# First dense stage of a graph network: 512-row groups, one normalization step for three, bias sums in PSUM

## What was changed

Groups have 512 nodes (4 rows per partition; 97 full groups and a rest), and the steps are written out, without a loop. Both sums with biases are made in PSUM by TensorE: an identity matmul adds x, a matmul over three bf16 parts of the bias adds the bias, and for y the product with W1 lands in the same bank. GpSimd keeps only the indirect transfers. The statistics of three normalizations (of three different groups) are put in one tile, and variance, root, reciprocal and shift are computed for the three at once; mean and variance are put together by hand from the two halves that the statistics instruction leaves. Records come in ten chunks of 1,250 edges with two buffers, and VectorE's part of a chunk is spread over three steps, between `first_combine` and `first_vector`. The diff, cut (the removed lines are in the listing above; the arithmetic of the records is the same, in `record_degrees`, `record_links` and `record_rest`):

```diff
+        b3 = s.sb("b3", [1, (HEADS + 2) * D])
+        b3p = [s.sb(f"b3p{n}", [1, (HEADS + 2) * D], BF16) for n in range(3)]
...
+            nc.vector.tensor_tensor(b3[:, (HEADS + 1) * D:], b3[:, (HEADS + 1) * D:], b3[:, HEADS * D:(HEADS + 1) * D], ALU.add)
+            nc.vector.memset(K.eps[:], EPS)
+            v.drain()
...
+LT = 4
+KR = 10
+XSLOTS, RSLOTS = 4, 5
+REC_FIRST, REC_EVERY = 5, 9
...
+def record_gathers(nc, gp, s, R, K, r):
+    gp.wait_ge(s.rec_idx, 2)
+    if r >= 2:
+        gp.wait_ge(s.rec_made, r - 1)
+    for n in range(2):
+        for t in range(KR):
+            nc.gpsimd.indirect_dma_start(R.inf[r % 2][:, n, t, :], None, K.info[:, :],
+                                         bass.IndirectOffsetOnAxis(ap=R.idx[:, n, r * KR + t:r * KR + t + 1], axis=0)
+                                         ).then_inc(s.by_name[f"rec_info{r % 2}"], 16)
...
+def record_step(n, part):
+    r, at = divmod(n - REC_FIRST, REC_EVERY)
+    return r if at == part and n >= REC_FIRST else None
...
+def first_sync(sp, s, F, K, groups, n):
+    if n < len(groups):
+        c, (at, q) = n, groups[n]
+        if c >= XSLOTS:
+            sp.wait_ge(s.s_y, c - XSLOTS + 1)
+        sp.dma_start(F.x[c % XSLOTS][0:q], tile_rows(K.x, at, q)).then_inc(s.ld[c % XSLOTS], 16)
+    if 0 <= n - 7 < len(groups):
+        c, (at, q) = n - 7, groups[n - 7]
+        sp.wait_ge(s.s_row, c + 1)
+        sp.dma_start(tile_rows(K.rows, at, q), F.row[c % RSLOTS][0:q]).then_inc(s.st[c % RSLOTS], 16)
...
+def first_tensor(nc, pe, s, F, K, groups, n):
+    NG = len(groups)
+    if n + 1 < NG:
+        c, (at, q) = n + 1, groups[n + 1]
+        pe.wait_ge(s.ld[c % XSLOTS], 16 * (c // XSLOTS) + 16)
+        if c >= 2:
+            pe.wait_ge(s.s_h1, c - 1)
+        nc.tensor.matmul(F.xa[c % 2][0:q], K.ident[0:q, 0:q], F.x[c % XSLOTS][0:q], start=True, stop=False)
+        nc.tensor.matmul(F.xa[c % 2][0:q], K.onesb[0:3, 0:q], K.b3s[:, HEADS:HEADS + 1, :].to_broadcast((3, LT, D)),
+                         start=False, stop=True).then_inc(s.s_xa, 1)
+    if 0 <= n - 1 < NG:
+        c, (at, q) = n - 1, groups[n - 1]
+        pe.wait_ge(s.s_h1, c + 1)
+        if c:
+            pe.wait_ge(s.s_c1, c)
+        for t in range(LT):
+            last = nc.tensor.transpose(F.t1[:, t, 0:q], F.h1[0:q, t, :], K.ident[0:q, 0:q])
+        last.then_inc(s.s_t1, 1)
+    if 0 <= n - 4 < NG:
+        c, (at, q) = n - 4, groups[n - 4]
+        pe.wait_ge(s.s_h3, c + 1)
+        if c:
+            pe.wait_ge(s.s_c3, c)
+        for t in range(LT):
+            last = nc.tensor.transpose(F.t3[:, t, 0:q], F.row[c % RSLOTS][0:q, t, D:2 * D], K.ident[0:q, 0:q])
+        last.then_inc(s.s_t3, 1)
+    if 0 <= n - 1 < NG:
+        c, (at, q) = n - 1, groups[n - 1]
+        if c >= 2:
+            pe.wait_ge(s.s_x3, c - 1)
+        nc.tensor.matmul(F.y[c % 2][0:q], K.ident[0:q, 0:q], F.x[c % XSLOTS][0:q], start=True, stop=False)
+        pe.wait_ge(s.s_c1, c + 1)
+        for t in range(LT):
+            nc.tensor.matmul(F.y[c % 2][0:q, t, :], F.ht1[:, t, 0:q], K.w1[:], start=False, stop=False)
+        nc.tensor.matmul(F.y[c % 2][0:q], K.onesb[0:3, 0:q], K.b3s[:, HEADS + 1:HEADS + 2, :].to_broadcast((3, LT, D)),
+                         start=False, stop=True).then_inc(s.s_y, 1)
+    if 0 <= n - 4 < NG:
+        c, (at, q) = n - 4, groups[n - 4]
+        pe.wait_ge(s.s_c3, c + 1)
+        if c:
+            pe.wait_ge(s.s_row, c)
+        for t in range(LT):
+            last = nc.tensor.matmul(F.g[0:q, t, :], F.ht3[:, t, 0:q], K.wd[:], start=True, stop=True)
+        last.then_inc(s.s_g, 1)
...
+def first_scaled(n, groups):
+    parts = [k for k, lag in enumerate((0, 2, 3)) if 0 <= n - lag < len(groups)]
+    if not parts:
+        return None
+    q = max(groups[n - (0, 2, 3)[k]][1] for k in parts)
+    return slice(parts[0] * LT, (parts[-1] + 1) * LT), q
...
+def first_scalar(nc, act, s, F, K, groups, n):
+    NG = len(groups)
+    if 0 <= n - 1 < NG:
+        c, (at, q) = n - 1, groups[n - 1]
+        act.wait_ge(s.s_t1, c + 1)
+        if c:
+            act.wait_ge(s.s_y, c)
+        nc.scalar.copy(F.ht1[:, :, 0:q], F.t1[:, :, 0:q]).then_inc(s.s_c1, 1)
+    if 0 <= n - 4 < NG:
+        c, (at, q) = n - 4, groups[n - 4]
+        act.wait_ge(s.s_t3, c + 1)
+        if c:
+            act.wait_ge(s.s_g, c)
+        nc.scalar.copy(F.ht3[:, :, 0:q], F.t3[:, :, 0:q]).then_inc(s.s_c3, 1)
+    if part := first_scaled(n, groups):
+        k, q = part
+        act.wait_ge(s.s_stat, n + 1)
+        nc.scalar.activation(F.sd[0:q, k], F.var[0:q, k], ACT.Sqrt, bias=K.eps[0:q, :], scale=1.0 / D).then_inc(s.s_sd, 1)
+        act.wait_ge(s.s_sc, n + 1)
+    if 0 <= n - 2 < NG:
+        c, (at, q) = n - 2, groups[n - 2]
+        if c:
+            act.wait_ge(s.s_x3, c)
+        for t in range(LT):
+            nc.scalar.activation(F.h2[0:q, t, :], F.y[c % 2][0:q, t, :], ACT.Relu, bias=F.shift[0:q, LT + t:LT + t + 1],
+                                 scale=F.rstd[0:q, LT + t:LT + t + 1])
+        nc.scalar.drain().then_inc(s.s_h2, 1)
+    if n < NG:
+        c, (at, q) = n, groups[n]
+        if c:
+            act.wait_ge(s.s_t1, c)
+        for t in range(LT):
+            nc.scalar.activation(F.h1[0:q, t, :], F.xa[c % 2][0:q, t, :], ACT.Relu, bias=F.shift[0:q, t:t + 1],
+                                 scale=F.rstd[0:q, t:t + 1])
+        nc.scalar.drain().then_inc(s.s_h1, 1)
+    if 0 <= n - 3 < NG:
+        c, (at, q) = n - 3, groups[n - 3]
+        row = F.row[c % RSLOTS]
+        for t in range(LT):
+            nc.scalar.activation(row[0:q, t, D:2 * D], row[0:q, t, 0:D], ACT.Relu,
+                                 bias=F.shift[0:q, 2 * LT + t:2 * LT + t + 1],
+                                 scale=F.rstd[0:q, 2 * LT + t:2 * LT + t + 1])
+        nc.scalar.drain().then_inc(s.s_h3, 1)
...
+def first_combine(nc, v, s, F, K, groups, n):
+    NG = len(groups)
+    if part := first_scaled(n, groups):
+        k, q = part
+        st = F.st[0:q, k]
+        nc.vector.tensor_tensor(F.diff[0:q, k], st[:, :, 1], st[:, :, 4], ALU.subtract)
+        nc.vector.tensor_tensor(F.var[0:q, k], st[:, :, 2], st[:, :, 5], ALU.add)
+        nc.vector.tensor_tensor(F.mean2[0:q, k], st[:, :, 1], st[:, :, 4], ALU.add)
+        v.drain()
+        nc.vector.tensor_tensor(F.diff[0:q, k], F.diff[0:q, k], F.diff[0:q, k], ALU.mult)
+        v.drain()
+        nc.vector.scalar_tensor_tensor(out=F.var[0:q, k], in0=F.diff[0:q, k], scalar=D / 4.0, in1=F.var[0:q, k],
+                                       op0=ALU.mult, op1=ALU.add)
+        nc.vector.drain().then_inc(s.s_stat, 1)
+    if 0 <= n - 4 < NG:
+        c, (at, q) = n - 4, groups[n - 4]
+        v.wait_ge(s.s_g, c + 1)
+        nc.vector.tensor_tensor(F.row[c % RSLOTS][0:q, :, 2 * D:ROW], F.g[0:q],
+                                K.bdrow[0:q, :].unsqueeze(1).to_broadcast((q, LT, HEADS)), ALU.add)
+        nc.vector.drain().then_inc(s.s_row, 1)
...
+def first_stats(nc, F, src, q, k):
+    for t in range(LT):
+        nc.vector.bn_stats(F.st[0:q, k * LT + t, :], src[0:q, t, 0:D])
...
+def first_vector(nc, v, s, F, K, groups, n):
+    NG = len(groups)
+    if part := first_scaled(n, groups):
+        k, q = part
+        v.wait_ge(s.s_sd, n + 1)
+        nc.vector.reciprocal(F.rstd[0:q, k], F.sd[0:q, k])
+        v.drain()
+        nc.vector.scalar_tensor_tensor(out=F.shift[0:q, k], in0=F.mean2[0:q, k], scalar=-0.5, in1=F.rstd[0:q, k],
+                                       op0=ALU.mult, op1=ALU.mult)
+        nc.vector.drain().then_inc(s.s_sc, 1)
+    if n + 1 < NG:
+        c, (at, q) = n + 1, groups[n + 1]
+        v.wait_ge(s.s_xa, c + 1)
+        first_stats(nc, F, F.xa[c % 2], q, 0)
+    if 0 <= n - 1 < NG:
+        c, (at, q) = n - 1, groups[n - 1]
+        v.wait_ge(s.s_y, c + 1)
+        first_stats(nc, F, F.y[c % 2], q, 1)
+    if 0 <= n - 2 < NG:
+        c, (at, q) = n - 2, groups[n - 2]
+        row = F.row[c % RSLOTS]
+        v.wait_ge(s.s_h2, c + 1)
+        if c >= RSLOTS:
+            v.wait_ge(s.st[c % RSLOTS], 16 * (c // RSLOTS))
+        nc.vector.scalar_tensor_tensor(out=row[0:q, :, 0:D], in0=F.h2[0:q], scalar=0.25, in1=F.y[c % 2][0:q],
+                                       op0=ALU.mult, op1=ALU.add).then_inc(s.s_x3, 1)
+        v.drain()
+        first_stats(nc, F, row, q, 2)
+    v.drain()
...
+    groups = node_groups(K)
+    NG, NR = len(groups), K.NT // KR
+    with phase(nc, "first", FIRST_NAMES + REC_NAMES, ["ld", "st"], RSLOTS) as (block, s):
+        F = first_bufs(s)
+        R = record_bufs(s, K)
...
+            record_gathers(nc, gp, s, R, K, 0)
+            for r in range(NR):
+                if r + 1 < NR:
+                    record_gathers(nc, gp, s, R, K, r + 1)
+                record_scatters(nc, gp, s, R, K, r)
+            for u in range(2):
+                gp.wait_ge(s.by_name[f"rec_sent{u}"], len(range(u, NR, 2)) * (16 * 2 * KR))
...
+            for n, k in enumerate(("src", "dst")):
```

(261 more changed lines are left out.)

119 lines of the change are left out of this document (7 added, 112 removed).

## What the kernel has to compute

```python
h = relu(layernorm(x));   x = x + L0(h)      # no edge: x + b2
h = relu(layernorm(x));   x = x + (h @ W1) + b1   # graph convolution, self loop alone
h = relu(layernorm(x));   x = x + h / 4           # mean of hops: only the node itself
h = relu(layernorm(x));   x = x + L3(h)      # gate = softmax(h @ W_dict + b_dict), 8 heads of h @ W[k]
```

## The kernel as it stood

| quantity | value |
|---|---|
| median of 3 runs | 5776.49 us (5775.02 to 5787.75) |
| the profiled execution: its time, its span | 5791.19 us, 5789.6 us |
| busy over the span: TensorE, its weight loads | 3257.7 us (56%), 1827.7 us (32%) |
| busy: VectorE, ScalarE, GpSimd | 3969.6 us (69%), 2258.6 us (39%), 2594.8 us (45%) |
| first stage, 1100 to 1200 us, busy of 100: TensorE, VectorE, ScalarE, GpSimd | 46.88, 80.76, 53.03, 59.03 |
| first stage, granted TensorE clock | 0.50 |
| first transpose of the first and of the last group's h1 | 427.2 us, 1588.8 us |

### Its profile

How to read it: one execution, slowest core, us unless ns; L and a number is a source line. 1 busy time by engine, 2 the same in 40 slices (tenths; PEclk the granted TensorE clock), 3 DMA queues, 4 the chain that set the end, 5 groups by cost and what they waited for, 6 DMA issues and landing times. The chain is left out here.

```text
span 5789.6 us, 64167 instructions
## 1 busy us (share of the span) xinstructions
PE 3257.7 (56%) x11069; PEld 1827.7 (32%) x11069; DVE 3969.6 (69%) x13588; ACT 2258.6 (39%) x4509; POOL 2594.8 (45%) x2150
## 2 busy tenths in 40 slices
PE   4764444444437647758221443332322299999998
PEld 1224443434414424424111442222222223333332
DVE  6988888888837676778545554434544378888888
ACT  2335555555537744425254121001323234444443
POOL 3546665666526625344231536777888700000000
PEclk9985555555557768879555555555555599999999
DMA  2002222222223312222464873334333222222221
GB/s 98 0 20 58 75 67 73 67 67 74 67 59 84 86 43 57 49 41 58 95 168 117 200 173 68 75 76 87 75 80 81 74 71 73 69 69 69 72 71 47
DMA packets 646979, 442.23 MB, mean 76 GB/s; under 512 B 279420, under 2 KB 588775, under 8 KB 646491
## 3 DMA queue, kind: packets, MB, share of 16 engines
q1 hardware_dynamic: 367097, 248.63, 15.1%
q0 software_dynamic: 134272, 121.82, 10.5%
q10 hardware_dynamic: 145475, 70.43, 4.6%
HBM read 233.73 MB, written 210.61 MB: 77 GB/s over the span
## 5 line engine op out<-in xcount | busy, mean ns | idle before, releaser
L1941 PE MATMUL last_ps_z<-k_w,last_at 128*128 128x512 f32 (+1 forms) x1580 | 881.6, 640 | 0.0
L1996 DVE SCALAR_TENSOR_TENSOR last_res<-last_z,last_gate,last_res 128x128 f32<-128x128 f32 x2765 | 775.1, 346 | 47.9 <-issue 5.6
L1964 ACT ACTIVATE last_z<-last_ps_z 128x1024 f32<-128x1024 f32 (+1 forms) x395 | 404.8, 1025 | 664.2 <-PE last_ps_z L1942 664.2
L1916 POOL DMA_DIRECT2D out<-last_res x79 | 42.7, 541 | 1109.1 <-DVEq L1999 1109.1
L743 POOL DMA_INDIRECT gat_g<-gat_out,gat_rec x200 | 252.6, 1263 | 405.5 <-DMA gat_rec<-records_d 322.6
L1848 PE MATMUL first_ps_t<-k_ident,first_row 128*128 128x128 f32 (+1 forms) x395 | 104.3, 429 | 490.7 <-ACTq L1805 490.7
L743 POOL DMA_INDIRECT gat_g<-in_x,gat_rec x200 | 259.8, 1299 | 230.7 <-issue 208.6
L1942 PE MATMUL last_ps_z<-k_b3s,k_onesb 3*128 3x512 bf16 (+1 forms) x790 | 304.2, 385 | 0.0
L1357 POOL DMA_INDIRECT hop_g<-hop,hop_rec x200 | 253.4, 1267 | 90.6 <-issue 58.5
L398 POOL DMA_INDIRECT first_recinf<-node_info,first_recidx x200 | 256.2, 1281 | 68.8 <-issue 68.5
L1941 PEld LDWEIGHTS last_ps_z<-k_w,last_at 128*128 128x128 f32 (+1 forms) x1580 | 233.8, 187 | 161.5 <-issue 161.5
(11 more groups left out here) (377 smaller groups left out, 9563.2 us busy)
## 6 DMA issues: line engine op xcount, KB each, us to landing
node_rows<-first_row SPq DMA_DIRECT2D x78, 660.0 KB
last_row<-node_rows SPq DMA_DIRECT2D x78, 660.0 KB
...
```

The source lines that it names most:

```text
L1941: nc.tensor.matmul(ps_z[b][0:q, hs, :], at_[w][:, t, 0:q], K.w3[:, hs, :], start=True, stop=False)
L1964: nc.scalar.activation(z[w][0:q, t], ps_z[b][0:q], ACT.Relu).then_inc(s.zread[b], 1)
L1996: nc.vector.scalar_tensor_tensor(out=res[w][0:q, t, :], in0=z[w][0:q, t, k, :], scalar=gate[w][0:q, t, k:k + 1], in1=before, op0=ALU.mult, ...
```

## Expected

A serial loop of TensorE's 7.8 us and 4.7 us outside it was to bound the changed stage: 97 steps of 12.5 us, 1212, plus 52 for records, 1264 against 1162; shaded to 85 us slower, 5860 us, between 5670 and 6000.

## Measured

The changed kernel takes 5837.55 us (median of 4 runs, 5833.75 to 5842.49) against 5778.86 us before: ratio 1.01, 95% interval 1.0082 to 1.0117, 58.7 us slower. The profiled execution's span went from 5789.6 to 5834.7 us, 45.1 more; the one of the kernel before that was profiled took 5791.19 us, 12 us above the median.

A forecast was written before the change was run, and what follows sets the result against it.

The forecast's parts named there:

- VectorE's pace: First stage before the change: VectorE was said to set the pace, at 14.9 us per 640 rows, records included.
- a small operation of VectorE: Kernel before, once per record chunk: said to take 6.60 us instead of 0.17 while GpSimd adds the biases.
- two sets of activations: ScalarE in the changed step, before TensorE may begin its next step: forecast at 1.8 us each.
- the part outside TensorE: Changed step: activations, about 0.9 us for add, reciprocal and shift, and hand-over, together 4.7 us.
- the hand-over: Changed step, within the time outside TensorE: forecast at 0.2 us.
- TensorE's part: Changed step, matmuls, transposes, products and logits: 10.6 us at clock 0.50, 7.8 us with the clock rising during the burst.
- the rise of the clock: TensorE's burst after idling in each step: starts at 0.50, stands at 0.97 some five microseconds on.
- ten record chunks: Changed stage: each record chunk adds 5.2 us to the steps, 52 us in all.
- The sum: Whole changed stage: 97 steps are 1212 us, with records 1264 against 1162, about 100 us slower.
- The shading: Forecast slowdown cut from about 100 to 85 us, for ScalarE reading PSUM and some bursts perhaps starting fast.
- VectorE's work: Changed stage: VectorE's work estimated to shrink to about 6 us per 512 rows.
- The strongest way to the other side: Clock stays at full through the idle 4.7 us: 140 us less, near 5640 us; chance of faster 0.33.

## Review

### Why the prediction was right

The cause of the 58.7 us is a loop of waits that the change built. VectorE executes in order, and the addition of the gate logits, which nothing else in the same step needs, stands before the reciprocal and the shift, which ScalarE's activations need. TensorE makes these logits last, so each step waits for the end of the one before. With that addition moved to the end of the step, and nothing else changed, the kernel takes 5390.5 us: 447 us less than the changed kernel and 6.9% less than the kernel before. What the change took off the other engines (VectorE's busy time over the run fell from 3969.6 to 3494.5 us, GpSimd's from 2594.8 to 2334.4) did not shorten the kernel, because no engine's amount of work paced the stage any more: of 1193 us TensorE was busy for 744, ScalarE for 571, VectorE for 466.

Point by point:

- The prediction said that the kernel before is held at VectorE's pace and that GpSimd's sums stretch a small operation of VectorE once per record chunk. Right: with these sums left out (and so the biases from the output), the kernel before takes 5586.8 us, 199 us less, the stretched operation falls from 6158 to 166 ns on average, and VectorE's busy time in the stage falls by 202 us, as much as the kernel gained.
- It said that each step runs TensorE's whole part in series with VectorE's addition, reciprocal and shift and two sets of activations. Right: VectorE waited for the logits 93 times, 645.6 us, and TensorE for the activations 95 times, 446.1 us.
- It put the part outside TensorE at 4.7 us. Measured: 4.17 us, from the end of the logits to the next identity matmul, in steps without a record chunk. Most of what was too large are the two sets of activations, 1.8 us each forecast, 1.61 and 1.67 measured from start to the next start (four take 1.51, read from PSUM); the hand-over, 0.2 forecast, took 0.04.
- It put TensorE's part at 10.6 us at clock 0.50 and 7.8 us with the burst speeding up on its way. Measured: 7.2 and 8.4 us, in steps of 11.41 and 12.52 us that alternate, 7.8 on average. The forecast put the rise of the clock at five microseconds into the burst; in one kind of step it came about four, in the other about six microseconds in, so that the mean fits better than either. The estimates for operations without a row of their own held: the 512-column identity matmul takes 2.05 us at the lower clock (2.0 forecast) and 1.10 at the upper, the bias matmul 0.60 and 0.39 (0.4).
- It put ten record chunks at 5.2 us each. The three steps of the chunk around 1031 to 1061 us leave TensorE idle for 4.69, 7.22 and 6.12 us instead of 4.17, 5.5 us more in all. The forecast had this from a chunk of 500 edges, and a chunk of 1,250 edges cost nearly the same.
- The sum was 97 steps of 12.5 us and 52 us of records, 1264 us; the transposes of h1 lie 1206.5 us apart from the first group to the last, 57.5 less. The size that was off is the step, by the 0.5 us outside TensorE, some 51 us in 97 steps; the first three steps, while the groups fill the stage, take 6.7, 6.7 and 9.7 us and make up most of the rest. From the last transposes to the next phase it took 35.7 us, 26.7 before, 9 us that the sum left out, and so the stage's end moved by 54.7.
- The sum gave about 100 us more and was shaded to 85, since activations that read PSUM and bursts that start fast might help. Both do, and little: an activation takes 0.457 us where it took 0.479, and three of 97 bursts start at the upper clock. The shading had the right sign and was too small.
- VectorE's work, put at about 6 us for a group of 512 rows, was 4.8 (466 us in 97 steps); it entered no sum.
- The strongest way to the other side, a clock that stays at full, was not what happened, but its price was nearly right: the prediction gave 5640 us, and with matmuls added that keep TensorE busy through the idle time, at clock 0.96, the kernel takes 5658.4 us. That it came so near is in part luck: a step there takes 9.67 us where 10.0 were forecast, and a record chunk adds some 8.5 us where 5.2 were.

How the 447 us divide can be read from the windows over the two stages, 1193 and 753 us long. With the addition moved, TensorE is idle for 139 us of its window instead of 449, 310 less, and the same instructions take it 614 us instead of 744, 130 less, at a granted clock of 0.87 instead of 0.71. So some seven tenths are the wait and three tenths the clock that the wait cost. Steps at one clock agree on the wait: with TensorE kept busy by added matmuls and the logits still in the loop, a step takes 9.67 us, with the addition moved 7.17 us, both at clock 1.00; 2.5 us, times 97 some 243 us, are an estimate of the wait without the record chunks. No run kept TensorE busy and moved the addition together.

The clock went with the idling: the stage was granted 0.71 in the changed kernel, where TensorE idles 4.17 us in a step without records, 0.87 with the addition moved, where it idles 1.5 us on average, and 0.96 with added matmuls in the gaps. The Trainium skill's page "TensorE: Matmul & The Clock Gate" (section "What's actually happening") says that the lower of two clocks is the default and that activity releases the upper. By that rule, the trace agrees.
